# A graph network's edge attention: the output bias added in pieces by VectorE, exponentials ahead of masks, score maxima last

## The chip, the cores and the metric

One core of one Trainium2 chip runs the whole program. The metric is the device time of one execution in microseconds (us); lower is better. Five engines work side by side, each with its own queue of instructions: TensorE (PE in the profile), VectorE (DVE), ScalarE (ACT), GpSimd (POOL) and SyncE (SP). They wait for each other through semaphores alone.

## The reference, cut to what matters

Two layers, each a graph part plus a "mix" part, followed by a mixture of experts, over 3125 nodes of width 256 with 50,000 edges. The change lies in layer 1, in its edge attention and in the bias of its mix:

```python
z = h @ W_func.T
concat_z = jnp.concatenate([z[edge_src], z[edge_dst], w], axis=-1)
e = jax.nn.leaky_relu(concat_z @ W_att.T, negative_slope=0.01)[:, 0]
m = jax.ops.segment_max(e, edge_dst, num_segments=N)
e_exp = jnp.exp(e - m[edge_dst])
denom = jax.ops.segment_sum(e_exp, edge_dst, num_segments=N)
agg = jax.ops.segment_sum((e_exp / denom[edge_dst])[:, None] * z[edge_src], edge_dst, num_segments=N)
...
x = x + _L1_gnn_ref(...) + _L1_mix_ref(...)      # the mix ends in  ... + bout
```

## The kernel before, in words

The program is a row of stages with a barrier between them. The edges are sorted by destination and stand in 440 tiles of 128 slots. Two tiles make a group, eight make a block, so there are 55 blocks; slots beyond the last edge are padding. The stage of the change ("e1") runs over these blocks on all engines at once.

For each tile GpSimd issues one gather (L1754, `p_edges1`): an indirect DMA that fetches 128 rows of 258 numbers from the table `tab1` in HBM; the row numbers are read from the tile `slots` in SBUF. The gathered tiles lie in a ring `g1` of four blocks, and a gather into a used place waits until TensorE has summed what lay there (semaphore `e1_sum`). After the last gather GpSimd adds the output bias of the mix to the whole of X, 125 partitions of 6400 numbers, in one instruction (L2270), and signals `bout_added`, for which VectorE waits at the start of the next stage, c1 (`v_c1`, first instruction L2095).

What is done with a block b, in the names of the code:

- `v1_scores` (L1770, DVE): waits for the rows of the block and adds up `gs`, one score per slot. `v1_far` (L1762, DVE) makes the mask `far` of the block, ahead of need.
- `a1_scores` (L1841, ACT, eight instructions): turns mask and score into `xe`, from which `t1_scores` (L1885, PE) makes the scores per node in PSUM.
- `v1_max` (DVE): two reductions (L1777) and seven small steps (L1782 to L1793) that give the running maximum.
- `a1_exp` (ACT): one small exponential (L1847) and eight large ones (L1855, L1856).
- `v1_prob` (L1800, DVE, two instructions): the larger of two exponentials, the leaky slope's branch. Both operands lie in SBUF.
- `t1_turn` (L1895, PE), `a1_turned` (L1866, ACT): transpose and copy the probabilities; `t1_sum` (L1907, PE): the weighted sums, in two pairs of groups.
- `v1_acc` (L1809, DVE, four instructions): adds the sums to `AGG`. TensorE may start the sum of a group only when the sum two groups before has been added (`e1_acc`).

The work of a block is spread over three turns of the loop: turn b does scores and maximum of block b, exponentials, probabilities and the first pair's sums of block b-1, and the second pair's sums and all additions of block b-2. The order within a turn is written out by hand, for each engine apart, and is what the change moves.

Of the kernel before, what the change touches and what calls it, by code (L numbers as in the profile page):

```python
# [17 lines left out]
NT = 25  # L18
# [69 lines left out]
def gps_kernel(nc, A, out):  # L88
    ctx = ExitStack()
    with ctx:  # L90
# [1667 lines left out]
        def v1_far(v, b):  # L1758

            if b >= 2:  # L1760
                v.wait_ge(S("e1_x"), TB * (b - 1))
            v.tensor_tensor(far[:, b % 2, :].rearrange("p (k r) -> p k r", k=TB),  # L1762
                            iota[:, 1:R + 1].unsqueeze(1).broadcast_to([128, TB, R]),
                            slots_[:, b * TB:(b + 1) * TB, 0].unsqueeze(2).broadcast_to([128, TB, R]), ALU.not_equal)
# [8 lines left out]
        def v1_max(v, b):  # L1773

            for pair in range(2):
                v.wait_ge(S("e1_dt"), 2 * b + pair + 1)
                v.tensor_reduce(gmx[:, b % 2, 2 * pair:2 * pair + 2],  # L1777
                                scores(b, pair).rearrange("p (w e) -> p w e", w=2), AX_X, ALU.max)
            v.drain()
            g, q = slice(b * GB, (b + 1) * GB), b % 2  # L1780
            after = slice(b * GB + 1, (b + 1) * GB + 1)
            v.tensor_tensor(gmx[:, q, :], gmx[:, q, :], dG[:, g], ALU.add)  # L1782
            v.drain()
            v.scalar_tensor_tensor(lk[:, q, :], gmx[:, q, :], 0.01, gmx[:, q, :], ALU.mult, ALU.max)
            v.drain()
            v.tensor_tensor_scan(mrun[:, after], blk_new[:, g], lk[:, q, :], mrun[:, b * GB:b * GB + 1],
                                 ALU.add, ALU.max)
            v.drain()
            v.tensor_tensor(fall[:, q, :], mrun[:, g], blk_new[:, g], ALU.add)
            v.tensor_tensor(bsA[:, q, :], dG[:, g], mrun[:, after], ALU.subtract)  # L1790
            v.scalar_tensor_tensor(bsB[:, q, :], dG[:, g], 0.01, mrun[:, after], ALU.mult, ALU.subtract)
            v.drain()
            v.tensor_tensor(fall[:, q, :], fall[:, q, :], mrun[:, after], ALU.subtract).then_inc(S("e1_max"), 1)  # L1793
# [18 lines left out]
        def v_e1(v):  # L1812

            v.wait_ge(S("a1_dg"), 1)
            v.tensor_copy(dG[:, :], psum[1][0:R, 0:G1])
            v.memset(mrun[:, 0:1], FAR)
            v1_far(v, 0)
            for b in range(NB1 + 2):
                if b < NB1:
                    v1_scores(v, b)  # L1820
                if b >= 2:
                    if b % 2 == 0:
                        n = min(2, NB1 - (b - 2))
                        loaded = load_blocks(gblk1, (b - 2) * GB, n * GB)
                    blocks = loaded[b % 2 * GB:][:GB]
                    v1_acc(v, b - 2, 0, blocks)
                    v1_acc(v, b - 2, 1, blocks)
                if b < NB1:
                    v1_max(v, b)
                if 1 <= b <= NB1:  # L1830
                    v1_prob(v, b - 1)
                if b + 1 < NB1:
                    v1_far(v, b + 1)

        def a1_scores(a, b):
            q = b % 2
# [32 lines left out]
        def a_e1(a):  # L1869

            for b in range(NB1 + 1):
                if b < NB1:
                    a1_scores(a, b)
                if b >= 1:
                    a1_exp(a, b - 1)
                    a1_turned(a, b - 1)

        def t1_scores(t, b):
# [212 lines left out]

        def v_c1(v):
            seed(v, "c1_d")
            v.wait_ge(S("bout_added"), 1)
            v.tensor_scalar(has[:, :], den[:, :], 0.0, None, ALU.is_gt)  # L2095
            v.tensor_scalar(rden[:, :], den[:, :], 1e-30, None, ALU.max)
            v.drain()
            v.reciprocal(rden[:, :], rden[:, :])
            v.tensor_scalar(hasn[:, :], has[:, :], -1.0, 1.0, ALU.mult, ALU.add)
            v.drain()  # L2100
            with v.Fori(0, NT // U5) as i:
                tiles5 = ds(i * U5, U5)
                x5, xn5, agg5 = X[:, tiles5, :], XN[:, tiles5, :], AGG[:, tiles5, :]
                for u in range(U5):
                    n = ds(i * U5 + u, 1)
                    ps = psum[2 + u]
                    v.wait_ge(S("c1_p"), done(i, u))
                    v.scalar_tensor_tensor(hn[:, u, :], turn(AGG[:, n, :]), rden[:, n], ps[0:R, 0:D], ALU.mult, ALU.add)
                    xr = turn(X[:, n, :])
                    v.tensor_tensor(xr, xr, ps[0:R, D:2 * D], ALU.add).then_inc(S("c1_d"), 1)  # L2110
                v.drain()

                v.tensor_tensor(hn[:, :, :], hn[:, :, :], has[:, tiles5].unsqueeze(2).broadcast_to([R, U5, D]), ALU.mult)
                v.tensor_tensor(agg5, xn5, hasn[:, tiles5].unsqueeze(2).broadcast_to([R, U5, D]), ALU.mult)
                v.drain()  # L2115
                v.tensor_tensor(hn[:, :, :], hn[:, :, :], agg5, ALU.add)  # L2116
                v.drain()
                v.scalar_tensor_tensor(hn[:, :, :], hn[:, :, :], 0.0, xn5, ALU.max, ALU.add)  # L2118
                v.drain()
                v.tensor_tensor(x5, x5, hn[:, :, :], ALU.add)  # L2120
                v.drain()
# [101 lines left out]
        @block.gpsimd  # L2223
        def _(p):
            p.iota(iotaI[:, :], [[1, MAXG]], base=0, channel_multiplier=0)
            p.iota(nodeI[:, :], [[1, NT]], base=1, channel_multiplier=NT)
            p.iota(laneI[:, :], [[1, 1]], base=0, channel_multiplier=1)
            p.iota(spareI[:, :], [[128, M1]], base=1, channel_multiplier=1)
            p.memset(ident[:, :], 0.0)
            p.memset(ones[:, :], 1.0)  # L2230
            p.memset(tri[:, :], 1.0)
            p.memset(upto[:, :], 1.0)
            p.memset(last[:, :], 1.0)
            p.memset(att2[:, :], 0.0)
            p.memset(zeros[:, :], 0.0)
            p.memset(hm32[:, :], 0.0)
            p.memset(hm64[:, :], 0.0)
            p.memset(eps_t[:, :], EPS)
            p.memset(tiny_t[:, :], 1e-6)
            p.memset(no_edge[:, :], float(2 * NT))  # L2240
            p.memset(AGGW[:, :, :], 0.0)
            p.drain()
            p.affine_select(out=ident[:, :], in_=ident[:, :], compare_op=ALU.not_equal, fill=1.0, base=0,
                            pattern=[[-1, 128]], channel_multiplier=1)
            p.affine_select(out=tri[:, :], in_=tri[:, :], compare_op=ALU.is_gt, fill=0.0, base=0,
                            pattern=[[1, 128]], channel_multiplier=-1)
            p.affine_select(out=upto[:, :], in_=upto[:, :], compare_op=ALU.is_ge, fill=0.0, base=0,
                            pattern=[[1, 128]], channel_multiplier=-1)
            p.affine_select(out=last[:, :], in_=last[:, :], compare_op=ALU.is_ge, fill=0.0, base=-127,
                            pattern=[[0, 128]], channel_multiplier=1)  # L2250
            p.affine_select(out=no_edge[:, :], in_=no_edge[:, :], compare_op=ALU.is_gt, fill=0.0, base=1 - TAIL,
                            pattern=[[0, 1]], channel_multiplier=1)
            p.drain().then_inc(consts, 1)
            p.wait_ge(S("placed"), 1)
            p.wait_ge(S("slots_clear"), 16 * CLEARS)
            p_columns(p, 0, 0, SOON, slot0)
            p.wait_ge(S("placed"), 2)
            p_columns(p, 0, SOON, EC, slot0)
            p_passed(p, MIXED0)
            p_edges0(p)  # L2260
            p.wait_ge(S("placed"), 4)
            p_columns(p, 1, 0, GATED, slot1)
            p_passed(p, ROUTED0)
            p.wait_ge(S("rows_clear"), 16 * -(-NT * D // 512))
            p.sem_inc(S("holds_waits"), 1)
            p_expert(p, m0, hrow0, yt0,
                     also=lambda n: p_columns(p, 1, GATED + n * EXPERT, GATED + (n + 1) * EXPERT, slot1))
            p_columns(p, 1, LATER, EC, slot1)
            p_edges1(p)
            p.tensor_tensor(X[:, :, :], X[:, :, :], bc(boutb[0:R, :]), ALU.add).then_inc(S("bout_added"), 1)  # L2270
            p_passed(p, SUMMED1)
            p_c1(p)
            p_passed(p, ROUTED1)
            p_expert1(p)
# [214 lines left out]
```

## Time and profile before

| what | value |
|---|---|
| median of 3 runs | 2918.75 us (2918.62 to 2919.99) |
| the profiled execution | 2910.32 us, its span 2908.6 us |
| busy share of the span | PE 66%, POOL 66%, PEld 51%, DVE 47%, ACT 31% |
| the stage e1, first gather to c1's first instruction | 1775.2 to 2393.3 us |
| gathers in it | 440, mean 995 ns, median 946 ns |
| L2270, the bias | 13.66 us, once, at 2346.8 us |

The profile comes from one execution, and its own time is 8.4 us below the median of the runs. The shares are averages over unlike stages: what a change in e1 is worth has to be read within 1775 to 2393 us.

### The profile page before, as it was taken

How to read it: one execution, taken by the hardware profiler on the slowest of the kernel's cores; microseconds unless marked ns; L12 is line 12 of the kernel's file. 1: busy time of each engine (PE TensorE's matmuls, PEld its weight loads, DVE VectorE, ACT ScalarE, POOL GpSimd, SP SyncE). 2: the span in 40 equal slices, each digit the busy share in tenths (PEclk: the TensorE clock that was granted, in tenths of full speed). 3: DMA queues.
4: the chain of work that ended last, by engine and by line, in shares of the span. 5: the costliest groups of instructions: out<-in, count | busy, mean ns of one | idle time of the engine just before them, and what ended most of it. 6: DMA issues, size and time to landing. Idle time of an engine off the chain costs nothing. (4 is left out here: it accounts for less than half of the span.)

```text
span 2908.6 us, 30363 instructions
## 1 busy us (share of the span) xinstructions
PE 1927.3 (66%) x8147; PEld 1483.3 (51%) x8147; DVE 1369.4 (47%) x2945; ACT 896.5 (31%) x2465; POOL 1921.2 (66%) x1882
## 2 busy tenths in 40 slices
PE   1588990078776556359991995767777756689960
PEld 0356770066664334347771553555555542678860
DVE  7644660057654443540006443666666658601118
ACT  0233330022232221212120443666666630133320
POOL 3777777777777777876777777777777741044430
PEclk7788995568786767559995897888888878589985
DMA  4110000154443333132321002333334440189962
GB/s 155 28 29 3 2 2 1 43 156 139 131 139 100 102 98 71 25 103 91 104 84 52 22 22 72 101 104 104 102 102 102 96 36 36 38 298 325 328 232 108
DMA packets 120067, 282.60 MB, mean 97 GB/s; under 512 B 49686, under 2 KB 61821, under 8 KB 110447
## 3 DMA queue, kind: packets, MB, share of 16 engines
q0 software_dynamic: 75328, 138.94, 19.1%
q1 hardware_dynamic: 43288, 135.52, 13.6%
q10 hardware_dynamic: 1300, 6.40, 0.5%
q8 instruction: 60, 0.98, 0.1%
q14 instruction: 91, 0.75, 0.1%
HBM read 246.60 MB, written 34.13 MB: 97 GB/s over the span
## 5 line engine op out<-in xcount | busy, mean ns | idle before, releaser
L811 POOL DMA_INDIRECT slot<-rec,place x782 | 817.9, 1046 | 278.6 <-issue 236.5
L1754 POOL DMA_INDIRECT SCR<-tab,slots x440 | 437.9, 995 | 139.9 <-issue 120.3
L846 POOL DMA_INDIRECT SCR<-tab,slots x416 | 440.0, 1058 | 131.7 <-issue 91.1
L878 PE MATMUL bank<-SCR 128*125 128x256 f32 x832 | 304.4, 530 | 314.3 <-DMA SCR<-tab,slots 284.6
L878 PEld LDWEIGHTS bank<-SCR 128*125 128x125 f32 x832 | 209.4, 265 | 399.0 <-issue 282.1
L894 DVE TENSOR_TENSOR AGG<-AGG,bank 125x256 f32 x416 | 175.3, 421 | 266.3 <-PE bank L878 241.7
L1907 PE MATMUL bank<-SCR,WD 128*125 128x258 f32 x880 | 266.0, 460 | 19.1 <-DVE AGG L1809 18.8
L866 ACT ACTIVATE SCR<-SCR,slots 128x125 f32<-128x125 bf16 x416 | 126.0, 386 | 371.6 <-DVE SCR L854 371.5
L1907 PEld LDWEIGHTS bank<-SCR,WD 128*125 128x125 f32 x880 | 193.7, 233 | 80.8 <-issue 31.2
L1895 PE MATMUL bank<-ident,WD 125*128 125x125 f32 x440 | 99.8, 398 | 167.7 <-DVE WD L1800 167.7
L1809 DVE SCALAR_TENSOR_TENSOR AGG<-AGG,SCR,bank 125x258 f32 x220 | 106.2, 483 | 181.3 <-PE bank L1907 178.8
L1895 PEld LDWEIGHTS bank<-ident,WD 125*128 125x128 f32 x440 | 76.3, 205 | 181.5 <-DVE WD L1800 181.1
L1841 ACT ACTIVATE SCR<-SCR 128x125 f32<-128x125 bf16 x440 | 133.3, 388 | 54.1 <-DVE SCR L1770 54.1
L1969 POOL DMA_INDIRECT xnT<-hrow,idxX x64 | 61.6, 962 | 132.3 <-DVEq L231 110.7
L1980 POOL DMA_INDIRECT yt<-xnT,toX x64 | 63.6, 994 | 124.0 <-DVE xnT L2062 115.7
L2062 DVE TENSOR_TENSOR xnT<-bank,WD 128x256 f32<-128x256 f32 x64 | 27.1, 424 | 241.9 <-PE bank L2011 241.9
L2000 PE MATMUL bank<-xnT,SCR 128*128 128x128 f32 x1024 | 129.2, 280 | 8.0 <-DMA SCR<-in_L_ffn_w 7.9
L2000 PEld LDWEIGHTS bank<-xnT,SCR 128*128 128x128 f32 x1024 | 123.3, 194 | 20.1 <-DMA SCR<-in_L_ffn_w 18.3
L1866 ACT COPY WD<-bank 128x500 f32<-128x500 f32 x110 | 63.3, 575 | 213.1 <-PE bank L1895 213.0
L2011 PE MATMUL bank<-SCR 128*128 128x256 f32 x512 | 121.0, 379 | 0.0
L854 DVE TENSOR_TENSOR SCR<-iota,slots 128x1000 bf16<-128x1000 f32 x52 | 62.2, 1197 | 124.5 <-SPq L231 123.2
L1438 DVE TENSOR_TENSOR xnT<-bank,xnT 128x256 f32<-128x256 f32 (+1 forms) x32 | 13.6, 424 | 226.5 <-PE bank L1388 226.5
(332 smaller groups left out, 3810.7 us busy)
## 6 DMA issues: line engine op xcount, KB each, us to landing
SCR<-in_L_ffn_w SPq DMA_DIRECT2D x80, 1024.0 KB, 7.8
SCR<-tab,slots POOLq DMA_INDIRECT x856, 2.8
slot<-rec,place POOLq DMA_INDIRECT x782
XN<-in_edge_attr SPq DMA_DIRECT2D x48, 256.0 KB, 3.1
hrow<-XN SPq DMA_DIRECT2D x10, 625.0 KB
SCR<-yt ACTq DMA_DIRECT2D x10, 625.0 KB
tab<-SCR SPq DMA_DIRECT2D x25, 126.0 KB
X<-in_x SPq DMA_DIRECT2D x1, 3125.0 KB
```

What stands on the lines that cost most here:

```text
L811: p.indirect_dma_start(table, bass.IndirectOffsetOnAxis(ap=place[0:lanes, c:c + 1], axis=0), rec[0:lanes, c, :], None).then_inc(S(f"sent{q ...
L846: p.indirect_dma_start(g0[:, u, :], None, tab0, bass.IndirectOffsetOnAxis(ap=slots_[:, t, 1:2].bitcast(I32), axis=0)).then_inc(S(f"rows_in ...
L866: a.activation(sel[:, t % RING0, :], cmp[:, b % 2, k * R:(k + 1) * R], ACT.Identity, scale=slots_[:, t, 2:3]).then_inc(S("e0_sel"), 1)
L878: t.matmul(psum[2 + n % 4][0:R, 0:D], sel[:, n % RING0, :], g0[:, n % RING0, :], start=True, stop=True).then_inc(S("e0_sum"), 1)
L894: v.tensor_tensor(a, a, psum[2 + n % 4][0:R, 0:D], ALU.add).then_inc(S("e0_acc"), 1)
L1754: p.indirect_dma_start(g1[:, t % (RING1 * TB), :], None, tab1, bass.IndirectOffsetOnAxis(ap=slots_[:, t, 1:2].bitcast(I32), axis=0)).then_ ...
L1809: v.scalar_tensor_tensor(a, a, rsc[:, b % 2, w:w + 1], psum[6 + g % 2][0:R, 0:ROW1], ALU.mult, ALU.add).then_inc(S("e1_acc"), 1)
L1841: a.activation(xe[:, q, k, :], far[:, q, k * R:(k + 1) * R], ACT.Identity, bias=gs[:, q, k:k + 1], scale=-BIG).then_inc(S("e1_x"), 1)
L1895: m = t.transpose(psum[4 + j % 2][:, k * 128:k * 128 + R], E1[:, j % 2, k * 128:(k + 1) * 128], ident[0:R, 0:R])
L1907: m = t.matmul(psum[6 + g % 2][0:R, 0:ROW1], Ps[:, j % 2, w * GT1 + k, :], g1[:, (g * GT1 + k) % (RING1 * TB), :], start=(k == 0), stop=(k ...
L2000: k = t.matmul(psum[2 + n % 2][:, f * 128:(f + 1) * 128], ewX[:, q, h * F1 + f * 128:h * F1 + (f + 1) * 128], xgTX[:, n % 2, h, :], start= ...
L2011: k = t.matmul(psum[4 + n % 4][:, 0:D], htX[:, n % 2, f, :], ewX[:, q, 2 * F1 + f * D:2 * F1 + (f + 1) * D], start=(f == 0), stop=(f == FC ...
```

## The change

Three things are altered. In VectorE's loop the maximum of block b goes behind the probabilities of block b-1 and the mask of block b+1. In ScalarE's loop the exponentials of block b-1 go ahead of `a1_scores` of block b. And the bias is no longer added by GpSimd at the end of the stage: VectorE adds it in five instructions of 125 x 1280, at the ends of the turns 2, 10, 18, 26 and 34; the semaphore goes.

```diff
@@ def v_e1(v)
-                if b < NB1:
-                    v1_max(v, b)
                 if 1 <= b <= NB1:
                     v1_prob(v, b - 1)
                 if b + 1 < NB1:
                     v1_far(v, b + 1)
+                if b < NB1:
+                    v1_max(v, b)
+                if b % TB == 2 and b // TB < NT // U5:
+                    x5 = X[:, b // TB * U5:(b // TB + 1) * U5, :]
+                    v.tensor_tensor(x5, x5, boutb[0:R, :].unsqueeze(1).broadcast_to([R, U5, D]), ALU.add)
@@ def a_e1(a)
             for b in range(NB1 + 1):
+                if b >= 1:
+                    a1_exp(a, b - 1)
                 if b < NB1:
                     a1_scores(a, b)
                 if b >= 1:
-                    a1_exp(a, b - 1)
                     a1_turned(a, b - 1)
@@ def v_c1(v)
-            v.wait_ge(S("bout_added"), 1)
@@ the GpSimd queue
             p_edges1(p)
-            p.tensor_tensor(X[:, :, :], X[:, :, :], bc(boutb[0:R, :]), ALU.add).then_inc(S("bout_added"), 1)
```

On VectorE, in turn 18 of e1, there stood between the last addition to AGG and the scores of the next turn (SCR holds masks and maxima, WD the exponentials):

```order
L1777 TENSOR_REDUCE SCR<-bank 125x2 x2
L1782 TENSOR_TENSOR SCR<-SCR 125x4
L1784 SCALAR_TENSOR_TENSOR SCR<-SCR 125x4
L1786 SCALAR_TENSOR_TENSOR SCR<-blk_new,SCR 125x4
L1789 TENSOR_TENSOR SCR<-SCR,blk_new 125x4
L1790 TENSOR_TENSOR SCR<-SCR 125x4
L1791 SCALAR_TENSOR_TENSOR SCR<-SCR 125x4
L1793 TENSOR_TENSOR SCR<-SCR 125x4
L1800 TENSOR_TENSOR WD<-WD 125x512 x2
L1762 TENSOR_TENSOR SCR<-iota,slots 128x1000
L1770 TENSOR_TENSOR SCR<-SCR,slots 128x8
```

In the changed kernel the same stretch of VectorE's queue holds (L1836 is the new piece of the bias, g2b the tile of the bias):

```order
L1800 TENSOR_TENSOR WD<-WD 125x512 x2
L1762 TENSOR_TENSOR SCR<-iota,slots 128x1000
L1777 TENSOR_REDUCE SCR<-bank 125x2 x2
L1782 TENSOR_TENSOR SCR<-SCR 125x4
L1784 SCALAR_TENSOR_TENSOR SCR<-SCR 125x4
L1786 SCALAR_TENSOR_TENSOR SCR<-blk_new,SCR 125x4
L1789 TENSOR_TENSOR SCR<-SCR,blk_new 125x4
L1790 TENSOR_TENSOR SCR<-SCR 125x4
L1791 SCALAR_TENSOR_TENSOR SCR<-SCR 125x4
L1793 TENSOR_TENSOR SCR<-SCR 125x4
L1836 TENSOR_TENSOR X<-X,g2b 125x1280
L1770 TENSOR_TENSOR SCR<-SCR,slots 128x8
```

The large instructions with both operands in SBUF, L1800 and L1762, moved from behind the maximum to before it, and in five turns a third kind stands behind it.

On ScalarE one turn before the change reads (the copies L1866 end the turn before):

```order
L1866 COPY WD<-bank 128x500 x2
L1841 ACTIVATE SCR<-SCR 128x125 x8
L1847 ACTIVATE SCR<-SCR 125x4
L1855 ACTIVATE WD<-bank,SCR 125x256
L1856 ACTIVATE WD<-bank,SCR 125x256
```

After the change (its lines stand three further down) it reads:

```order
L1859 ACTIVATE WD<-bank,SCR 125x256
L1844 ACTIVATE SCR<-SCR 128x125 x8
L1869 COPY WD<-bank 128x500 x2
L1850 ACTIVATE SCR<-SCR 125x4
L1858 ACTIVATE WD<-bank,SCR 125x256
```

The exponentials now come straight after the copies, and the eight score instructions behind them.

## Rows read from the trace of the kernel before

**Rows 1.** Groups of instructions of the page: the gathers.

```profile
L1754 POOL DMA_INDIRECT SCR<-tab,slots x440 | 437.9, 995 | 139.9 <-issue 120.3
```

**Rows 2.** The gathers L1754 in windows: from:to length, POOL busy (count), PEclk, DMA share, GB/s.

```profile
1775.10:2305.20 530.10, 405.98 (x408) 0.81 0.39 102
1786.10:1901.30 115.20, 88.49 (x88) 0.77 0.39 102
1901.30:2045.20 143.90, 109.71 (x112) 0.83 0.39 104
```

**Rows 3.** Waits within 1800 to 2346 us: us in total, times, longest.

```profile
DVE AGG L1809 <- PE bank L1907: 164.7, 198, 2.3
POOL SCR L1754 <- PE bank L1907: 13.4, 44, 0.3
DVE SCR L1770 <- DMA SCR<-tab,slots: 10.9, 8, 4.1
```

**Rows 4.** Timeline of two turns: start us, length us, engine, line, what, [idle before].

```profile
2013.66 1.28 DVE L1800 TENSOR_TENSOR WD<-WD 125x512 f32<-125x512 f32 x2
...
2014.57 1.20 POOL L1754 DMA_INDIRECT SCR<-tab,slots  x1 [0.30 <-issue]
2014.87 1.19 DVE L1762 TENSOR_TENSOR SCR<-iota,slots 128x1000 bf16<-128x1000 f32 x1
...
2016.07 0.95 POOL L1754 DMA_INDIRECT SCR<-tab,slots  x1 [0.30 <-issue]
...
2098.94 1.20 DVE L1762 TENSOR_TENSOR SCR<-iota,slots 128x1000 bf16<-128x1000 f32 x1
...
2099.55 1.41 POOL L1754 DMA_INDIRECT SCR<-tab,slots  x1 [0.30 <-issue]
```

**Rows 5.** Timeline of the end of the stage, same columns.

```profile
2334.10 0.17 DVE L1770 TENSOR_TENSOR SCR<-SCR,slots 128x8 f32<-128x8 f32 x1 [4.09 <-DMA SCR<-tab,slots]
...
2339.46 1.28 DVE L1777 TENSOR_REDUCE SCR<-bank 125x2 f32<-125x512 f32 x2
...
2342.24 0.16 DVE L1793 TENSOR_TENSOR SCR<-SCR 125x4 f32<-125x4 f32 x1
...
2346.81 13.66 POOL L2270 TENSOR_TENSOR X<-X,g2b 125x6400 f32<-125x6400 f32 x1
2348.25 12.26 DVE L1770 TENSOR_TENSOR SCR<-SCR,slots 128x8 f32<-128x8 f32 x1 [3.53 <-DMA SCR<-tab,slots]
...
2370.85 0.16 DVE L1770 TENSOR_TENSOR SCR<-SCR,slots 128x8 f32<-128x8 f32 x1
...
2378.79 1.29 DVE L1800 TENSOR_TENSOR WD<-WD 125x512 f32<-125x512 f32 x2
...
2381.97 0.21 ACT L1847 ACTIVATE SCR<-SCR 125x4 f32<-125x4 f32 x1
...
2384.57 0.52 ACT L1856 ACTIVATE WD<-bank,SCR 125x256 f32<-125x256 f32 x1
...
2386.03 0.48 DVE L1809 SCALAR_TENSOR_TENSOR AGG<-AGG,SCR,bank 125x258 f32 x1 [0.39 <-PE bank L1907]
2386.43 1.29 DVE L1800 TENSOR_TENSOR WD<-WD 125x512 f32<-125x512 f32 x2
...
2393.28 0.18 DVE L2095 TENSOR_SCALAR has<-AGG 125x25 f32<-125x25 f32 x1 [0.27 <-ACTq L231]
```

**Rows 6.** All engines in windows: PE PEld DVE ACT POOL busy, PEclk, DMA share, GB/s.

```profile
2330.00:2340.00 10.00, 7.03 (x26) 5.34 (x24) 2.58 (x7) 6.05 (x19) 7.56 (x8) 0.75 1.02 79
...
2350.00:2360.00 10.00, 0.00 (x0) 0.00 (x0) 10.00 (x1) 0.00 (x0) 10.00 (x1) 0.50 1.00 80
2360.00:2361.00 1.00, 0.00 (x0) 0.00 (x0) 0.79 (x2) 0.45 (x2) 0.47 (x1) 0.50 0.45 50
2361.00:2362.00 1.00, 0.65 (x2) 0.58 (x3) 0.69 (x2) 1.00 (x4) 0.00 (x0) 0.50 0.00 0
```

**Rows 7.** Groups of VectorE in the stage c1, 2394 to 2462 us.

```profile
L2120 DVE TENSOR_TENSOR X<-X,SCR 125x1280 f32 x5 | 7.6, 1510 | 0.4
```

## The prediction

> **What bounds the kernel now.** I went first to the groups of instructions, to find what in the stage e1 comes most often, and looked at how regular it is. The 440 gathers take 995 ns each on average [rows 1] where an undisturbed one takes 0.95 us [rows 4], and behind each lies an issue gap of 0.30 us. In the list of waits the gathers wait for TensorE's sums never longer than that same 0.3 us [rows 3], so the ring is never full for long. One gather after the other, 1.25 us apart, is therefore the pace: eight are 10.0 us, and with what stretches them 530.1 us pass over 408 of them, 51 blocks [rows 2], which is 10.39 us a block. VectorE waits for rows only 8 times in that part (10.9 us), and 198 times for TensorE's sums (164.7 us) [rows 3]: the chain of computation is just as long as the gathers' pace, and the two run abreast. A faster chain alone gives nothing before the last gather; it only ends sooner after it.
>
> The second thing to read is what stretches a gather. At 2098.94 VectorE starts L1762, 1.20 us long, both operands in SBUF. The gather that starts at 2099.55, in the midst of it, takes 1.41 us instead of 0.95; it got what it needed when L1762 ended at 2100.14. The gather at 2014.57 started within L1800 and took 1.20 us; L1762, which began 0.30 us after that gather did, cost it nothing more, and the next gather at 2016.07 came just after L1762's end and was not touched [rows 4]. So a gather needs something of SBUF for a short moment right at its start, and a large VectorE instruction with two SBUF operands withholds it until it ends. Over 408 gathers the excess is 405.98 - 408 x 0.946 = 20.0 us [rows 2], 0.39 us a block. From 1901.3 to 2045.2 us it is 109.71 - 112 x 0.946 = 3.8 us over 14 blocks, 0.27 a block; from 1786.1 to 1901.3 it is 88.49 - 88 x 0.946 = 5.2 over 11, 0.48 a block. The middle stretch is lower because there the two rhythms had locked into the good position that 2014.57 shows.
>
> The third is the end. GpSimd is through with its last gather when L2270 starts at 2346.81 [rows 5], but the rows come late: the DMA engines are full (share 1.02 in 2330 to 2340, 1.00 in 2350 to 2360) and go quiet between 2360 and 2361 [rows 6]. I take 2361.2 for the landing of block 54. L1770 of block 53, whose rows came at 2348.25, is held under it until 2360.5 [rows 5]. It looks like a loss of 12.1 us. It is less: block 54 could not have begun before 2361.2. What was lost is the work of turn 53, which could have been done by then; turn 54 began at 2370.85 instead of 2361.2: 9.6 us.
>
> **The change part by part.**
>
> *The bias leaves GpSimd.* Turn 53 runs under the wait for block 54's rows. It needs 2370.85 - 2360.5 = 10.3 us from 2348.25, so it ends at 2358.7, 2.5 us ahead of the landing. Gain 9.6 us. Were that cover absent (rows of 54 early), the gain would be 12.1.
>
> *The new order, after the last rows.* Before, from L1770 of block 54 (2370.85) to c1's L2095 (2393.28) it was 22.4 us: maximum of 54, only then the probabilities of 53 at 2378.79, 7.7 us more to the last addition of 53 (end 2386.51), probabilities of 54 at 2386.43, and 6.85 us to the end [rows 5]. In the new order the probabilities of 53 follow the four additions directly. How long those take when the sums are ready is shown by turn 52: 2334.10 to 2339.46, 5.4 us. Then 7.7 and 6.85: 19.9 us together, 2.5 us less. The maximum of 54 lies beside it: at 5.4 + 1.2 = 6.6, plus 2.9 (2339.46 to 2342.40) is 9.5, and its exponentials take 3.1 (2381.97 to 2385.09), so 12.6, just under the 13.1 at which the probabilities of 54 are due. Turn 52 ran at a granted clock of 0.75 [rows 6]. Of its 5.4 us, four additions of 0.48 and some 0.7 of issue leave 2.8 for TensorE's sums; at the full 2.4 GHz throughout they might be 1.4 shorter (an estimate: half, as if all had run at 1.2 GHz). I take 3 us, ends 2 and 4.
>
> *The new order, in the steady part.* One turn in hand: additions 4.0 to 5.4, L1800 twice and L1762 2.4, maximum 2.9: 9.3 to 10.7 us against a pace of 10.4 or more. ScalarE and TensorE do no more than before. So the chain becomes a little shorter than the gathers' pace, VectorE will wait for rows in nearly each turn, and the pace itself is what counts. No instruction is added, but their position relative to the gathers moves. L1800's pair and L1762 are contiguous, starts at 0, 0.60 and 1.20. Let a gather's start fall anywhere in its cadence of 1.25 us. In 0.60/1.25 of the positions it hits the first L1800 (0.38 left on average) and the next gather, 1.25 after that L1800's end, hits L1762 with 0.46 left: 0.84 us. In the other 0.65/1.25 it hits the second L1800 with 0.35 left, and the next gather falls behind L1762. Mean 0.48 x 0.84 + 0.52 x 0.35 = 0.59 us a block, against 0.39 now. As each turn now starts from a landing, that is a fixed time after a gather, but the length of the additions varies by 1.4 us with the granted clock and with the even blocks' extra load of block numbers, I see no reason for a lock in a good position, and take the mean: 51 x (0.59 - 0.39) = 10 us lost. Ends: all blocks as in the best stretch, 0.27, a gain of 6 us; all in the bad position, 0.84, a loss of 23.
>
> *The bias on VectorE.* Five instructions like L2120, X plus a tile, 125 x 1280, 1.51 us [rows 7]. VectorE has room in each turn (wait for rows), where it lacks it the chain slips 1.5 us and makes it good in the next turns. But each is longer than the cadence of 1.25 and so is certain to catch a gather's start, with 1.51 - 0.63 = 0.88 left on average: 5 x 0.88 = 4.4 us. Ends 0 and 7.5.
>
> The Trainium skill ("SBUF — State Buffer", section "Who interferes with whom") says that a VectorE instruction with two SBUF inputs contends with a GpSimd instruction that reads SBUF, and that the one issued first has the port until it is done; L1770's 12.26 us and the gather of 1.41 us agree. The same section infers that such a tensor_tensor does not hold up the making of DMA descriptors. By that, order and bias would cost the gathers nothing; 1.41 us against 0.95 speaks against it for gathers that fetch their row numbers from SBUF.
>
> *Nothing else.* The removed wait in c1 ended long before (2360.5 against 2393.3); the DMA's slow last blocks follow the last gathers and shift with them.
>
> Sum against the profiled execution of 2910.3: -9.6 - 3 + 10 + 4.4 = +1.8, so 2912.1. The median of the runs stands 8.4 above that execution, so I forecast 2918.75 + 1.8, rounded 2921 us. What a measurement here can tell from no change is about 0.2%, 5.8 us: 2912.9 to 2924.6.
>
> **The rivals.**
>
> *Gathers keep their rhythm.* The new turn, started by a landing, may lock as the stretch 1901 to 2045 did. Then the order costs nothing or gains up to 6, the bias 2 to 4: -12.6 - 2 + 3 = about -12, 2907 us. For it: that stretch lasted 14 blocks [rows 2], and a fixed distance from landing to L1800 fixes the position. Against: the additions' varying length.
>
> *Gathers fall in the bad position.* The same fixed distance can put each gather's start into the first L1800: 0.84 a block. Then +23 - 12.6 + 4.4 = +15, 2934 us: slower. It decides from the point where the excess a block passes 0.39 + (12.6 - 4.4 + 5.8)/51 = 0.66 us. For it: additions of 4.0 us put L1800 close to a gather's start by the rows' spacing, and the early turns, some of which did wait for their rows, show 0.48 rather than 0.27. Against: it takes nearly all blocks.
>
> *The chain becomes longer than the pace.* If additions, now in one piece with the probabilities behind them, take 5.4 us in most turns, a turn is 10.7 us, 0.3 over the pace; 50 turns would be 15 us late at the end, 2930 us. TensorE's clock would have to stay low; between 1901 and 2045 it was 0.83 of full [rows 2], so a small chance.
>
> **How the numbers follow.** The forecast 0.37, the kept rhythm 0.28, the bad position 0.28, the longer chain 0.07. Faster by over 0.2%: the rival, and little of the forecast, 0.29. Slower by over 0.2%: both others, less their mild forms, 0.33. Same: 0.38. The forecast's own range is 2914 to 2928; with both signs in, the range is 2904 to 2934.
>
> **What will show it.** In the changed trace: no VectorE instruction of 12 us near 2350; from the last landing to L2098 some 19.5 us (right) or 22 (order's end gain wrong); L1770 waiting for DMA in over 40 turns (chain shorter than the pace) or hardly ever (third rival); and the busy time of the first 408 gathers: 386 us undisturbed, 406 before, 420 forecast, over 429 for the bad position, under 404 for the kept rhythm. Around each of the five L1836 one gather of 1.3 to 2.4 us. The forecast fails if gathers' excess is not set by chance position, in either direction.

## The result, and the profile after

The changed kernel takes 2900.5 us (median of 4 runs, 2898.3 to 2902.7) against 2918.7 us for the one before: ratio 0.9942, 95% interval 0.9927 to 0.9957. A second comparison, on the chip of the second batch below, gave 0.9933 (0.9918 to 0.9948). I had forecast 2921 us and a range from 2904, so the kernel came out faster than any time I allowed for.

Its profiled execution has a span of 2901.0 us. The busy shares are those of before within about a point. What moved lies in the stage e1. The end of it, in the timeline (start, length, engine, line, what, [idle before]), to be laid beside [rows 5]:

```profile
2337.82 0.17 DVE L1770 TENSOR_TENSOR SCR<-SCR,slots 128x8 f32<-128x8 f32 x1 [3.71 <-DMA SCR<-tab,slots]
...
2343.22 1.29 DVE L1800 TENSOR_TENSOR WD<-WD 125x512 f32<-125x512 f32 x2
...
2351.51 0.17 DVE L1770 TENSOR_TENSOR SCR<-SCR,slots 128x8 f32<-128x8 f32 x1 [3.27 <-DMA SCR<-tab,slots]
...
2361.51 0.17 DVE L1793 TENSOR_TENSOR SCR<-SCR 125x4 f32<-125x4 f32 x1
2364.74 0.17 DVE L1770 TENSOR_TENSOR SCR<-SCR,slots 128x8 f32<-128x8 f32 x1 [3.06 <-DMA SCR<-tab,slots]
...
2370.33 1.28 DVE L1800 TENSOR_TENSOR WD<-WD 125x512 f32<-125x512 f32 x2
...
2377.59 1.29 DVE L1800 TENSOR_TENSOR WD<-WD 125x512 f32<-125x512 f32 x2
...
2384.43 0.18 DVE L2098 TENSOR_SCALAR has<-AGG 125x25 f32<-125x25 f32 x1 [0.26 <-ACTq L231]
```

L1770 of block 53 takes 0.17 us, not 12.26 (a hold with no semaphore behind it: L2270 runs on GpSimd in that time); its turn is over 3 us before the rows of block 54 land; and turn 54 starts with that landing. From there to c1's first instruction it is 19.7 us, before 22.4. In the waits of 1800 to 2351 us (total, times, longest) VectorE now waits for rows 35 times, where in [rows 3] it was 8; that is two turns in three, not the 40 and more that I had named as the sign:

```profile
DVE AGG L1809 <- PE bank L1911: 94.2, 102, 1.7
DVE SCR L1770 <- DMA SCR<-tab,slots: 49.5, 35, 4.9
```

The first 408 gathers, the row that answers to the first of [rows 2] (from:to, length, busy, PEclk, DMA share, GB/s), of the first and of a second execution (after_again). Only the gathers are counted in it:

```profile
1775.50:2308.80 533.30, 409.18 (x408) 0.87 0.39 102
```

```profile
1772.25:2302.05 529.80, 405.66 (x408) 0.87 0.38 102
```

Their excess over 408 x 0.946 = 386.0 is 23.2 and 19.7 us; it was 20.0 before, and I had forecast 34. The granted TensorE clock of this stretch went from 0.81 to 0.87 of full, and the stretch got no shorter by it: the gathers' pace bounds it.

### The profile page after: what moved, and what is told of

It reads as the page before. It is cut to its first block and busy times, and to the rows that moved or that the text cites. A ratio compares the mean times of both kernels' runs of the same rounds, so it can differ in the third digit from the quotient of the medians.

```text
span 2901.0 us, 30367 instructions
## 1 busy us (share of the span) xinstructions
PE 1920.1 (66%) x8147; PEld 1464.4 (50%) x8147; DVE 1366.2 (47%) x2950; ACT 898.5 (31%) x2465; POOL 1904.8 (66%) x1881
## 5 line engine op out<-in xcount | busy, mean ns | idle before, releaser
L811 POOL DMA_INDIRECT slot<-rec,place x782 | 814.6, 1042 | 278.1 <-issue 235.4
L1754 POOL DMA_INDIRECT SCR<-tab,slots x440 | 441.0, 1002 | 140.0 <-issue 116.1
L1911 PEld LDWEIGHTS bank<-SCR,WD 128*125 128x125 f32 x880 | 180.7, 216 | 228.3 <-issue 177.8
L1378 PE MATMUL bank<-xnT,SCR 128*128 128x489 f32 x256 | 108.8, 584 | 10.3 <-DMA xnT<-in_L_ffn_b 8.7
L1889 PE MATMUL bank<-ident,SCR 128*125 128x128 f32 x440 | 95.9, 354 | 28.3 <-ACT SCR L1844 28.3
L1388 PE MATMUL bank<-SCR 128*128 128x256 f32 (+1 forms) x512 | 112.3, 380 | 3.0 <-ACT SCR L1418 3.0
```

Of the source, the lines that this page charges most:

```text
L811: p.indirect_dma_start(table, bass.IndirectOffsetOnAxis(ap=place[0:lanes, c:c + 1], axis=0), rec[0:lanes, c, :], None).then_inc(S(f"sent{q ...
L1378: j = t.matmul(psum[2 + f % 2][:, 0:m.used], w[:, h, :, f], xgT[:, u, h, 0:m.used], start=(h == 0), stop=(h == 1))
L1388: j = t.matmul(o[0:m.rows(k), :], ht[:, f, k * 128:k * 128 + m.rows(k)], ew2[:, u, f * D:(f + 1) * D], start=(f == 0), stop=(f == FC - 1))
L1754: p.indirect_dma_start(g1[:, t % (RING1 * TB), :], None, tab1, bass.IndirectOffsetOnAxis(ap=slots_[:, t, 1:2].bitcast(I32), axis=0)).then_ ...
L1911: m = t.matmul(psum[6 + g % 2][0:R, 0:ROW1], Ps[:, j % 2, w * GT1 + k, :], g1[:, (g * GT1 + k) % (RING1 * TB), :], start=(k == 0), stop=(k ...
```

## The experiments

Fifteen runs in four batches; five of them are the two kernels once more. Every ratio is against the kernel before, timed in the same batch. For each profiled execution I take the stage apart in the same three pieces: from the first gather to the end of the last ("gathers"), from there to L1770 of block 54 ("landing"), and from there to c1's first instruction ("way out"). "Excess" is the time of the first 408 gathers over 408 x 0.946 us, taken gather by gather; "rest" is the span less the stage.

| execution | gathers | excess | landing | way out | stage | rest |
|---|---|---|---|---|---|---|
| before | 571.6 | 20.0 | 24.1 | 22.4 | 618.1 | 2290.5 |
| before_again | 571.2 | 19.9 | 24.2 | 22.6 | 617.9 | 2295.7 |
| before_third | 574.7 | 23.4 | 24.2 | 22.6 | 621.5 | 2296.1 |
| before_fourth | 573.7 | 21.4 | 24.4 | 22.7 | 620.8 | 2302.7 |
| after | 574.8 | 23.2 | 14.4 | 19.7 | 608.9 | 2292.1 |
| after_again | 570.7 | 19.7 | 13.3 | 19.9 | 603.9 | 2292.0 |
| after_third | 574.3 | 23.0 | 14.6 | 19.8 | 608.7 | 2293.3 |
| bias_only | 572.5 | 21.7 | 13.9 | 23.6 | 610.0 | 2297.2 |
| order_only | 569.3 | 17.6 | 23.6 | 18.3 | 611.3 | 2293.0 |
| old_no_bias | 572.3 | 21.0 | 13.2 | 22.6 | 608.1 | 2292.4 |
| new_no_bias | 571.7 | 19.9 | 12.5 | 19.9 | 604.1 | 2293.9 |
| late_pieces | 569.5 | 17.5 | 12.7 | 19.9 | 602.1 | 2284.3 |
| shift_2 | 577.6 | 24.6 | 12.4 | 19.9 | 609.9 | 2291.1 |
| shift_4 | 578.3 | 25.6 | 11.8 | 19.9 | 609.9 | 2289.8 |
| after_spread | 572.0 | 20.8 | 1.8 | 19.9 | 593.7 | 2297.5 |
| best | 572.6 | 20.6 | 4.2 | 20.5 | 597.3 | 2293.9 |
| early_pieces | 573.3 | 21.8 | 2.1 | 19.5 | 594.9 | 2288.8 |

### The two halves of the change, apart

**before_again** is the kernel before, unchanged.

> The kernel before, unchanged, profiled once more. Its first profiled execution took 2910.3 us, its timed runs 2917.6 to 2920.0, while the changed kernel's profiled execution (2902.7) lies at the upper end of its own four runs. Theory A (the stage's end does it all: 6 us earlier start of turn 54, 3 us shorter way from there): a new execution near 2918 differs from the first outside the stretch 1775 to 2393 us, the stage itself again lasts 618 us. Theory B (in the usual execution the old order's chain of computation is longer than the gathers' pace, the first profile showed a lucky one): the stage lasts about 626 us, with the gathers waiting for TensorE's sums (waits longer than 0.3 us in total over 20 us) or their excess above 25 us over 408.

Measured: ratio 0.9997 (0.9984 to 1.001), stage 617.9 us. The longest wait of a gather for TensorE stays at 0.3 us and the excess at 19.9. Theory B asked for 626 us and falls: the two executions differ outside the stage (rest 2290.5 and 2295.7).

**bias_only.** Old order; GpSimd's instruction and the wait gone, and in VectorE's loop, after the mask:

```diff
                 if b + 1 < NB1:
                     v1_far(v, b + 1)
+                if b % TB == 2 and b // TB < NT // U5:
+                    x5 = X[:, b // TB * U5:(b // TB + 1) * U5, :]
+                    v.tensor_tensor(x5, x5, boutb[0:R, :].unsqueeze(1).broadcast_to([R, U5, D]), ALU.add)
```

> The bias in five VectorE pieces at the ends of turns 2, 10, 18, 26, 34, GpSimd's L2270 and the wait in c1 gone, both loops in the old order. Theory A: turn 53 runs under the wait for block 54's rows, -9.6 us, pieces cost 2 to 4 us of gather time: -6 to -8 us against before. Theory B: the same -6 to -8 at the end, and the pieces add 7.5 us to a chain that is already the longer one: -2 to +2 us.

Measured: ratio 0.9972 (0.996 to 0.9983), stage 610.0, 8 us less. That is what theory A said. The landing is 10 us shorter; the pieces' own holds come to 1.9 us, and the way out is 1 us longer, which I can't explain.

**order_only.** The changed kernel with L2270 and its wait put back and the five pieces taken out.

> Both loops in the new order, the bias still one GpSimd instruction at the end of the gathers. Theory A: turn 53 is held as before, only the way from block 54's rows to the next stage is 3 us shorter and the gathers' excess some 1 us higher: -1 to -3 us. Theory B: the chain shorter in every turn gives 8 to 10 us, the shorter end 3: -10 to -13 us.

Measured: ratio 0.9982 (0.9972 to 0.9991), stage 611.3, 7 us less. The hold is there as before:

```profile
2344.86 14.20 DVE L1770 TENSOR_TENSOR SCR<-SCR,slots 128x8 f32<-128x8 f32 x1 [2.46 <-DMA SCR<-tab,slots]
```

The result lies between the two theories. The way out is 4 us shorter (theory A said 3), the other 2 to 3 us are in the gathers, whose excess went down to 17.6 where theory A had it rise by 1 and the prediction by 10. Both orders scatter in their excess (19.9 to 23.4 and, without pieces, 17.5 to 20.6), so one execution does not show that the order gains here; a loss of 10 it does speak against.

**old_no_bias.**

> The kernel before without L2270 and its wait; this leaves the output bias of the second mix out of the result. It prices the hold of VectorE under L2270 alone, with no pieces. Both theories: turn 54 starts with the landing of its rows instead of 9.6 us after it, -9 to -10 us. If the hold cost nothing, 0; if it cost its whole 12.1 us, -12.

Measured: ratio 0.9956 (0.9939 to 0.9972), stage 608.1, 9.8 us less than before_again; the landing went from 24.2 to 13.2 us, and the gathers took back 1. The price of L2270 is thus 10 to 11 us, nearer to the 9.6 reckoned from turn 53 no longer fitting under the late landing than to the whole hold (12.3 us in the first execution, 13.4 in before_again).

### The changed kernel, its pieces and the late rows

**after_again** is the changed kernel once more.

> The changed kernel once more. Two profiles of the kernel before gave stages of 618.1 and 617.9 us from the first gather to c1, though their whole executions differ by 5 us; so the stage is steady and the rest of the program is not. Theory A: the stage lasts 609 us again and the whole is 9 us faster than before (ratio 0.997); the 18 us of the first comparison were half scatter of other stages. Rival: something outside the stage gains too, the ratio is 0.994 again and the stretches before 1775 us or after c1 are some 5 to 9 us shorter than in the kernel before.

Measured: ratio 0.9933 (0.9918 to 0.9948), stage 603.9, rest 2292.0. The stage alone does not give the 19 us of the ratio; more on this under before_fourth.

**new_no_bias.** The five pieces gone.

> The changed kernel without the five bias pieces; this leaves the output bias of the second mix out of the result. It prices the pieces in the new order. By the difference between the gathers' stretch of the changed kernel (574.8 us) and of order_only (569.3) the pieces cost 5.5 us: stage 603 to 604 us. If the pieces were free in the gathers and the 5.5 came from GpSimd's later work or chance: 608 to 609.

Measured: ratio 0.9924 (0.9905 to 0.9944), stage 604.1 us, as the first expectation had it. But after_again, with its pieces, has 603.9: against that the pieces cost nothing. One execution of each does not price 5 us.

**late_pieces.** The five pieces in turns 49 to 53. The diff leaves out the addition itself, which is as before.

```diff
-                if b % TB == 2 and b // TB < NT // U5:
-                    x5 = X[:, b // TB * U5:(b // TB + 1) * U5, :]
+                i = b - (NB1 - 1 - NT // U5)
+                if 0 <= i < NT // U5:
+                    x5 = X[:, i * U5:(i + 1) * U5, :]
```

> The changed kernel with its five bias pieces in turns 49 to 53 instead of 2 to 34. In turns 51 to 53 VectorE waits 3 us a turn for rows that the DMA engines deliver late, and a gather held up there delays nothing, as landing, not issue, sets the pace. If the pieces cost through held gathers: stage 604 us or a little over, 4 to 5 us less than the changed kernel's 609. If they cost VectorE's own 7.5 us: no gain, or a longer way to c1.

Measured: ratio 0.9934 (0.9917 to 0.995), stage 602.1, excess 17.5. The shortest stage with no change to the padding, and in the whole no difference from the changed kernel that its runs can tell. Of the executions in the new order, four have the pieces in turns 2 to 34 (the three of the changed kernel and after_spread: excess 23.2, 19.7, 23.0, 20.8) and four have none among the first 408 gathers (order_only, new_no_bias, late_pieces and best: 17.6, 19.9, 17.5, 20.6). The means are 2.8 us apart, no more than the spread within either group.

**after_spread.** The table of slots is cleared to zeros before the sort, so that all padding names row 0. Here it is filled with a number that depends on the lane (24 times the lane; `...` stands for lines left out):

```diff
-                    s.dma_start(flat[:, k:k + w], zeros[:, 0:w]).then_inc(S("slots_clear"), 16)
+                    fill = padI.bitcast(F32) if table is slot1 else zeros
+                    s.dma_start(flat[:, k:k + w], fill[:, 0:w]).then_inc(S("slots_clear"), 16)
...
+            p.iota(padI[:, :], [[0, 512]], base=0, channel_multiplier=24)
```

> The changed kernel with the padding slots of the second edge sort pointing at 128 different rows (24 times the lane) instead of all at row 0. The last 28 or so gathers fetch padding alone, and in the traces the DMA engines are full in just that stretch at 80 GB/s, while earlier gathers leave them 60% idle at 102 GB/s. If the same row for all lanes is the cause: the last rows land 2 us after the last gather instead of 14, turn 54 starts 12 us earlier, stage 597 us. If the slowness has another cause (the last blocks' place in the ring, other transfers): stage 609 as before.

Measured: ratio 0.9899 (0.9882 to 0.9917), stage 593.7; the rows of block 54 come 1.8 us after the last gather's end. The windows of all engines, of after and then of after_spread, near the end of the gathers (the last two columns are DMA share and GB/s):

```profile
2350.00:2360.00 10.00, 7.01 (x30) 5.57 (x31) 5.35 (x10) 4.97 (x14) 0.32 (x1) 0.83 0.95 79
```

```profile
2330.00:2340.00 10.00, 6.33 (x32) 4.81 (x32) 6.67 (x17) 6.22 (x20) 7.68 (x8) 1.00 0.35 102
2340.00:2350.00 10.00, 6.52 (x32) 4.99 (x32) 6.66 (x17) 6.57 (x20) 6.84 (x8) 1.00 0.37 107
```

See 79 GB/s at a DMA share of 0.95 against 107 GB/s at 0.37. In the gathers nothing but the row numbers of the padding differs (the fill also sets a padding slot's two other numbers, which as floats are next to nothing), so the late landing is caused by 128 lanes that fetch the same row. Why that is slow no run here shows.

### Does position set the excess?

**shift_2 and shift_4** are late_pieces with 2 and 4 small instructions before the probabilities in turns 1 to 50:

```diff
+                if 1 <= b < NB1 - 4:
+                    for _ in range(2):
+                        v.tensor_reduce(rs[:, 0:1], sd[:, :], AX_X, ALU.max)
+                        v.drain()
                 if 1 <= b <= NB1:
                     v1_prob(v, b - 1)
```

> late_pieces with two small VectorE instructions (a reduction of 125 x 5, never in the way of a gather, and a drain each) ahead of the probabilities in turns 1 to 50: L1800 and the mask L1762 start some 0.3 to 0.5 us later relative to the gathers. The gathers' excess over 408 was 17 to 20 us with nothing shifted. Theory A, position counts (a gather is held when a two-operand instruction began before it, so where the pair falls in the 1.25 us cadence sets the cost): the excess changes, by my hand model upward to 25 to 30 us, and the stage by as much. Theory C, it is only the number and length of such instructions: 17 to 20 again, stage 602 us.

> The same with four such pairs, a shift of 0.6 to 1.0 us. Theory A: the excess comes down again from that of shift_2, 22 to 27 us, as the cadence of 1.25 us comes round. Theory C: 17 to 20 us. If the turn should become longer than the pace (additions 4.0 to 5.4, shift 1, pair and mask 2.4, maximum 2.9: up to 11.7), VectorE stops waiting for rows and the excess counts no more.

Measured, first 408 gathers of late_pieces, shift_2 and shift_4:

```profile
1768.80:2296.60 527.80, 403.49 (x408) 0.87 0.38 103
```

```profile
1774.90:2309.80 534.90, 410.59 (x408) 0.88 0.38 101
```

```profile
1771.10:2306.90 535.80, 411.53 (x408) 0.90 0.38 101
```

Excess 17.5, 24.6 and 25.6 us with the same instructions that can hold a gather. In the traces L1800 starts 0.46 and 0.92 us later behind the last addition. One execution of each shift is little, but the nine executions of the new order without a shift lie between 17.5 and 23.2, their pieces' own holds included, and both shifts above them. The number of turns in which a gather starts inside the first L1800, where it is dearest, is 12 to 21 in those nine, 25 in shift_2 and 30 in shift_4. Theory C falls. shift_4 did not come down below shift_2, but lies within the range given for it. Against the nine's mean (20.5 us) the shifts cost 4 to 5 us, against late_pieces alone 7 to 8.

The traces also say which turns the shift makes dearer. Where VectorE waited for the rows, L1800's pair and L1762 held gathers for 0.35 to 0.50 us a turn in the nine, and for 0.37 in both shifts. Where it had not waited, it was 0.24 to 0.40 us, and in the shifts 0.56 and 0.52. So the position counts through the turns that follow their predecessor directly.

### The rest of the program, and a faster version

**before_third and before_fourth, after_third.**

> A third profiled execution of the kernel before, to see where its executions differ. Theory A: the stage lasts 618 us once more, and the stretches before it (1775 and 1780 us so far) and behind it (515 and 516) scatter. Rival: the stage of the kernel before has a longer form, near 626 us, that the first two profiles did not catch.

> A fourth profiled execution of the kernel before. The stage lasted 618.1, 617.9 and 621.5 us, the rest of the span 2290.5, 2295.7 and 2296.1. Theory A: stage 618 to 622, rest 2290 to 2297, the same rest as in the changed kernel. Rival (something outside the stage is dearer in the kernel before): rest 2296 to 2300.

> A third profiled execution of the changed kernel. The stage lasted 608.9 and 603.9 us, the rest 2292.1 and 2292.0. Theory A: stage 603 to 610, by where the gathers meet VectorE's instructions, rest 2290 to 2297. Rival: rest again 2292 or less, so that the two kernels differ by 4 us where the code is the same.

Measured: stage 621.5, 620.8 and 608.7. Over four and three executions the stage is 619.6 and 607.2 us, 12.4 apart, and the rest 2296.2 (2290.5 to 2302.7) and 2292.5 (2292.0 to 2293.3), 3.8 apart. before_third has no longer form of the stage near 626. before_fourth's 2302.7 lies above even the rival's range, the other three fit theory A; after_third's 2293.3 is just above the rival's 2292. Scatter of that size (late_pieces has a rest of 2284.3) leaves the question open, save for the part told at the end.

**best.** Both tables filled by lane, and the pieces at the ends of turns 51 to 55 (`i = b - (NB1 - 4)`).

> The changed kernel with the padding slots of both edge sorts pointing at 128 different rows, and the five bias pieces at the ends of turns 51 to 55, where few or no gathers are left. Against the changed kernel: 12 us at the end of this stage (after_spread had 593.7 us with early pieces), 2 to 4 us for the pieces, 6 us at the end of layer 0's edge stage, whose last rows also come late (DMA share 0.81 at 1130 to 1140 us). Stage 589 to 592 us, whole 2878 to 2884 us, ratio 0.985 to 0.988. If late rows in layer 0 cost nothing, 6 us more.

Measured: ratio 0.9886 (0.9866 to 0.9906), 2887.4 us, slower than the 2878 to 2884 expected. The stage has 597.3, 4 us more than after_spread, against my 589 to 592: here the pieces stand where VectorE has no slack any more, and the rows of block 54 wait for it. L1838 is the piece, L1771 the scores of block 54, which start without any idle time before them:

```profile
2353.85 1.49 DVE L1838 TENSOR_TENSOR X<-X,g2b 125x1280 f32<-125x1280 f32 x1
2355.26 0.16 DVE L1771 TENSOR_TENSOR SCR<-SCR,slots 128x8 f32<-128x8 f32 x1
```

At the end of layer 0's edge stage, 1130 to 1140 us, the DMA share is 0.35 instead of 0.81, and from its last gather to the next stage it is 5.4 us instead of 11.1 (early_pieces 6.4, all others 11.1 to 11.9).

**early_pieces.** Both tables filled by lane, and all pieces between the first mask and the first L1770.

> Both kinds of padding spread over 128 rows, new order, and all five bias pieces before the first rows arrive, where VectorE waits 11 us anyway. Back to back they hold each gather until the running piece ends, so the cadence is 1.5 us instead of 1.25 for five gathers: 1 to 3 us, not 5. Against after_spread (593.7): stage 589 to 593 us. Whole ratio 0.985 to 0.989. Rival: each piece costs a full wait whatever its place: stage 594 again.

Measured: ratio 0.9907 (0.989 to 0.9923), stage 594.9. Both miss what I expected (589 to 593, 0.985 to 0.989), and by its number the rival (594) holds. Its reason does not: in the trace the five pieces held gathers for 0.7 us in all, in after_spread for 1.6. The other instructions held them for 1.9 us more than there, which eats the gain: the pieces' place is worth less than an execution's scatter.

Every timed run of the three versions with spread padding (2879.8 to 2893.6 us) is shorter than every one of the changed kernel (2894.3 to 2903.7); the intervals of the three overlap, and which is best stays open.

## Why the prediction was wrong, point by point

*What bounds the kernel.* Right. The gathers' pace and the end after them set the stage: in all seventeen executions 408 gathers have the same pace but for their holds, and but for one gather (0.9 us in before_fourth) none starts more than 0.31 us after the end of the one before.

*The bias leaves GpSimd, -9.6.* Right: landing 24.2 to 14.1 us on average, -10.1, and -11 in the old order with no pieces. That the hold of 12 us is worth only what the late rows leave of it holds.

*The way out, -3.* Right: 22.6 to 19.8, -2.8, and its inner times too: probabilities of 53 at 5.6 us after the start (5.4 said), end at 19.7 (19.9 said).

*The pieces, +4.4.* Mis-sized. Counted one by one in the first profile, the five gathers held by a piece took 1.21, 1.57, 1.09, 1.21 and 1.21 us, 1.6 us over 0.95 together. In the four executions with these pieces in the new order the sum is 1.3 to 1.6 us, 0.31 a piece and not 0.88. The position was not an even draw here: in 13 of the 20 cases the held gather started 1.09 to 1.11 us into the piece. The 2.8 us between the groups' means holds position or scatter besides.

*The new order in the steady part, +10.* This step failed. "I see no reason for a lock in a good position, and take the mean: 51 x (0.59 - 0.39) = 10 us lost." The order cost the gathers nothing that can be told. With the pieces' own holds taken off, the excess is 19.7 us on average over the nine executions of the new order without a shift (17.5 to 21.7), 0.39 us a block and not 0.59, and 20.9 over the six of the old order (19.8 to 23.4), 0.41. That is 1 us gained where 10 lost were forecast. Two things were wrong in it.

First, the size of a hold. I charged all that was left of the instruction at the gather's start (0.38 and 0.35 us on average), though the row I had read it from says less: 0.59 us left, 0.46 us held [rows 4]. In the seventeen executions 1159 gathers start inside such an instruction, and in 99% of them the hold is what is left less 0.13 us, within 0.05 us. And what starts ahead of the instruction is not held. The timeline after:

```profile
1985.26 0.95 POOL L1754 DMA_INDIRECT SCR<-tab,slots  x1 [0.30 <-PE bank L1911]
1985.30 1.49 DVE L1836 TENSOR_TENSOR X<-X,g2b 125x1280 f32<-125x1280 f32 x1
...
1986.51 1.09 POOL L1754 DMA_INDIRECT SCR<-tab,slots  x1 [0.30 <-issue]
```

```profile
2052.64 0.95 POOL L1754 DMA_INDIRECT SCR<-tab,slots  x1 [0.30 <-issue]
2052.73 1.29 DVE L1800 TENSOR_TENSOR WD<-WD 125x512 f32<-125x512 f32 x2
...
2053.89 0.95 POOL L1754 DMA_INDIRECT SCR<-tab,slots  x1 [0.30 <-issue]
2053.93 1.19 DVE L1762 TENSOR_TENSOR SCR<-iota,slots 128x1000 bf16<-128x1000 f32 x1
...
2055.14 0.95 POOL L1754 DMA_INDIRECT SCR<-tab,slots  x1 [0.30 <-issue]
```

A gather that starts 0.04 us before L1836 or L1762 is not held at all. By this rule a first L1800 holds only the gathers that start within 0.55 us of its 0.68, and so does the second; an estimate of the even mean from it (0.44 is 0.55 of the cadence of 1.25) is 0.44 x (0.28 + 0.46) + 0.44 x 0.28, and some 0.06 for gathers caught early in an L1762, 0.51 a block: 6 us lost, not 10.

Second, the even position. It carried the rest: the shifts gave 0.48 and 0.50 a block, about that mean, and the order as written 0.39. What the traces show of the difference is the kind of turn in the second fence, where the gathers start 0.09 us before L1800, 0.13 before the end of its pair and 0.04 before L1762, and none is held. Of 49 turns (2 to 50) the nine executions have 7 to 17 in which less than 0.1 us is held, 13 on average; an even position would give about 7 (an estimate: 0.17 us of the cadence of 1.25), and the old order has 0 or 1.

Most of them (70 of 114) are turns in which VectorE had not waited for rows, and these have a plain reason. The last hold of a turn sets the gathers' phase anew: in 43 to 49 of the 49 turns of each execution without a shift a gather starts about 1.8 or 2.4 us after the first L1800. If VectorE does not wait for rows, the next L1800 follows at a distance of its own, and so finds the gathers in a place that its predecessor has set. In the first profile of the changed kernel 8 of the 12 turns with under 0.1 us held are such turns: L1800 8.6 to 8.8 us after its predecessor's, a gather's start 0.07 to 0.16 us before it. Here the working had gone wrong before the mean was taken: VectorE was to wait for rows in nearly each turn, and it did so in 30 to 39 of them. That this explains all of the 0.39 is not shown. The shifts have 7 and 11 turns with under 0.1 us held, so shift_4 is dear in spite of them, through the turns in which the first L1800 is hit.

*The sum.* With the measured terms, gathers +0.5, landing -10.1, way out -2.8, the stage is 12.4 us shorter by means. That is the number of the kept-rhythm rival, priced -12, but not its mechanism. It named a distance from landing to L1800 that is fixed and locks the gathers into a good position. In the first profile of the changed kernel L1800 starts 3.5 to 5.8 us after L1770 in the turns 2 to 50, the gathers' position in it wanders over the whole cadence, and the sign that I gave for that rival, under 404 us for the first 408 gathers, did not come (409.2, 405.7 and 409.0). The lock was in the old order, where in each of the turns 12 to 26 of the first profile a gather started 0.90 to 0.98 us after the first L1800 (2014.57 in [rows 4] is one). That the rival's price fits is luck. Of the measured 18 us the remaining 6, and 8 of the 20 of the second comparison, lie outside the stage, where the forecast had nothing; the profiled executions show 3.8 of them, between means of a part that scatters over 12 us in the kernel before. Where they come from is open, save for 2 to 3 us told below.

## What to carry to other kernels

A hold is worth what lies beyond the next thing that would have made the held work wait; find the landing before pricing the hold. Where a periodic stream (gathers on GpSimd) meets a periodic loop on VectorE, read the size of a hold off the row itself, and do not price a reordering by an even position alone: each hold sets the stream's phase anew, and a turn that follows directly on its predecessor inherits that phase. Test it by shifting, over several executions. Padding of an index table is traffic: aim it at different rows.

## What the runs showed of the hardware that I had not expected

- Gathers of 128 rows that all name the same row keep the DMA engines full (share 0.95 to 1.0) at 79 to 80 GB/s, where different rows go at 102 to 107 GB/s and a share of 0.35 to 0.39. It cost 12.3 us at the end of this stage (landing 14.1 to 1.8) and 5 to 6 at the end of layer 0's.
- A large VectorE instruction with two SBUF operands (0.68, 1.19 and 1.49 us here) holds an indirect gather only if it started first, and then for what is left of it less 0.13 us. Gathers that started between 0.1 us before and 0.01 us after such an instruction, 210 in all, were held by 0.05 us at most. The small ones (0.16 to 0.18 us) hold none to a measurable degree.
- The five profiled executions of kernels that have L2270 in GpSimd's queue start layer 0's gathers at 573.0 to 574.5 us, the twelve others at 570.0 to 571.6, though L2270 comes some 1770 us later. Between the 64th and the 391st scatter L811 ahead of them it is 424.7 to 426.0 us with it and 422.4 to 423.5 without. That is 2 to 3 us of the rest. The cause was not found.
